# Inverse roots of the norms on GpSimd, turned tokens handed over through memory, and gate logits in four items

## The edit

The newton steps of seven of the eight norms of each kind leave VectorE; GpSimd computes (var + eps) ** -0.5 with a power and one Newton step, at S 7 and S 27. The first norm ahead of attention and the last norm ahead of the experts keep the 12 VectorE operations. XT is stored to a new array xn2T for each batch, and the shared expert loads its chunks from there and turns nothing; the row store stays for the experts. The logits are made in four items of two tiles, at S 47 to 50, and what follows them comes two steps later.

```diff
-              43: (1, "k", 4), 44: (1, "q", 5), 45: (1, "k", 5), 47: (-1, "lg", 0), 48: (-1, "lg", 1),
+              43: (1, "k", 4), 44: (1, "q", 5), 45: (1, "k", 5), 47: (-1, "lg", 0), 48: (-1, "lg", 1), 49: (-1, "lg", 2),
+              50: (-1, "lg", 3),
...
+            def store_turned(b):
+                sp.wait_ge(rot_done, done(("x2t", b, KH - 1, 1)))
+                sp.dma_start(d["xn2T"][bass.ds(b * H, H), :].rearrange("(k p) t -> p k t", p=P), XT[:]).then_inc(xt2_out, 16)
...
+                if b:
+                    store_turned(b - 1)
             store_x1(B - 1)
             store_xn2(B - 1)
+            store_turned(B - 1)
+            sp.wait_ge(xt2_out, 16 * B)
...
+            def inverse_root(n, count):
+
+                y = rstd[n]
+                pool.wait_ge(mv_ready[n], count)
+                own.inc(nc.gpsimd.tensor_scalar(spread[:], mv[n][:, :, 1], EPS, None, ALU.add))
+                own.wait(pool)
+                own.inc(nc.gpsimd.tensor_tensor(y[:], spread[:], minus_half[:], ALU.pow))
+                own.wait(pool)
+                own.inc(nc.gpsimd.tensor_tensor(refine[:], y[:], y[:], ALU.mult))
+                own.wait(pool)
+                own.inc(nc.gpsimd.tensor_tensor(refine[:], refine[:], spread[:], ALU.mult))
+                own.wait(pool)
+                own.inc(nc.gpsimd.tensor_scalar(refine[:], refine[:], -0.5, 1.5, ALU.mult, ALU.add))
+                own.wait(pool)
+                nc.gpsimd.tensor_tensor(y[:], y[:], refine[:], ALU.mult).then_inc(rstd_ready[n], 1)
...
+                if more and S == 7:
+                    inverse_root(0, b + 1)
+                if b and S == 27:
+                    inverse_root(1, b)
...
-                if more and 7 <= S <= 12:
-                    newton(0, 2 * (S - 7))
-                if prev and 26 <= S <= 31:
-                    newton(1, 2 * (S - 26))
...
-                if prev and S == 50:
+                if prev and S == 52:
                     shift_logits(b - 1)
-                if prev and S == 53:
+                if prev and S == 55:
                     finish_gates(b - 1)
...
+                    if kind == "aot" and b and h == 0 and half == 0:
+                        act.wait_ge(xt2_out, 16 * b)
...
-                        sp.wait_ge(turned_full, n - 1)
-                    sp.dma_start(XG[k % 2][:], rows("xn2", n)).then_inc(x_in[k % 2], 16)
+                        sp.wait_ge(xl_ready, n - 1)
+                    sp.dma_start(XG[k % 2][:], d["xn2T"][bass.ds(r * D, D), N * k:N * k + N].rearrange("(k p) t -> p k t", p=P)
+                                 ).then_inc(x_in[k % 2], 16)
...
+                if shared:
+                    act.wait_ge(x_in[k % 2], 16 * (r + 1))
+                    if not (isinstance(n, int) and n < 2):
+                        act.wait_ge(gu_full, KF * (n - 1))
+                    nc.scalar.copy(XH[k % 2][:], XG[k % 2][:]).then_inc(xh_ready, 1)
...
-            turn_tokens(0, 0)
+            if not shared:
+                turn_tokens(0, 0)
...
-                    if not (last and k == K - 1):
+                    if not shared and not (last and k == K - 1):
                         turn_tokens(r if k < K - 1 else r + 1, (k + 1) % K)
```

More of the change, by code:

```diff
@@ L121, in attention @@
             + [("proj", B - 1, i) for i in range(TT)] + [("x2t", B - 1, h, half) for half in range(2) for h in range(KH)]
-            + [("lg", B - 1, half) for half in range(2)])
+            + [("lg", B - 1, n) for n in range(4)])
     ORDER = HEAD + [item for V in range(-LEAD, LAST)
@@ L184, in attention @@
         nt2 = sb("nt2", [P, TT], F32)
+        minus_half = sb("minus_half", [P, TT], F32)
+        spread = sb("spread", [P, TT], F32)
+        refine = sb("refine", [P, TT], F32)
         shifted = sb("shifted", [P, TT, E], F32)
@@ L203, in attention @@
         xn2_out = sem("xn2_out")
+        xt2_out = sem("xt2_out")
         wh_ready = sem("wh_ready")
@@ L210, in attention @@
         rstd_ready = [sem(f"rstd_ready{n}") for n in range(2)]
+        mv_ready = [sem(f"mv_ready{n}") for n in range(2)]
         xn_ready = [sem(f"xn_ready{h}") for h in range(2)]
@@ L326, in _ @@
             own = Tally(pool_own)
+            own.inc(nc.gpsimd.memset(minus_half[:], -0.5))
             for n in range(2):
@@ L476, in gather_stats, with merge_stats @@
                     own.inc(nc.vector.bn_stats(stats[:, i, :], src[:, i, :]))
-            def merge_stats(n, tiles):
+            def merge_stats(n, tiles, last=False):
                 own.wait(dve)
                 for i in tiles:
-                    own.inc(nc.vector.bn_aggr(mv[n][:, i, :], stats[:, i, :]))
+                    step = nc.vector.bn_aggr(mv[n][:, i, :], stats[:, i, :])
+                    if last and i == tiles[-1]:
+                        step.then_inc(mv_ready[n], 1)
+                    else:
+                        own.inc(step)
             def newton(n, k):
@@ L529, in shift_logits @@
             def shift_logits(b):
-                dve.wait_ge(rot_done, done(("lg", b, 1)))
+                dve.wait_ge(rot_done, done(("lg", b, 3)))
                 own.inc(nc.vector.reduce_max(top[:], LG[:], AX.X))
@@ L592, in _ @@
                 if more and S in (4, 5):
-                    merge_stats(0, range(4 * (S - 4), 4 * (S - 3)))
-                if more and 7 <= S <= 12:
-                    newton(0, 2 * (S - 7) + 1)
+                    merge_stats(0, range(4 * (S - 4), 4 * (S - 3)), S == 5)
                 if prev and 21 <= S <= 24:
@@ L601, in _ @@
                         dve.wait_ge(xn2_ready[h], 2 * (b - 1))
-                    merge_stats(1, range(TT))
-                if prev and 26 <= S <= 31:
-                    newton(1, 2 * (S - 26) + 1)
-                if prev and S == 50:
+                    merge_stats(1, range(TT), True)
+                if prev and S == 52:
                     shift_logits(b - 1)
-                if prev and S == 53:
+                if prev and S == 55:
                     finish_gates(b - 1)
@@ L686, in empty @@
                 elif kind == "lg":
-                    _, b, half = item
+                    _, b, n = item
                     if b:
                         act.wait_ge(shifted_ready, b)
-                    out = nc.scalar.copy(LG[:, 4 * half:4 * half + 4, :], R[:, 0:4 * E].rearrange("p (t e) -> p t e", e=E))
+                    out = nc.scalar.copy(LG[:, 2 * n:2 * n + 2, :], R[:, 0:2 * E].rearrange("p (t e) -> p t e", e=E))
                 out.then_inc(rot_done, 1)
@@ L713, in _ @@
                     empty(item)
-                if V >= STEPS and V % STEPS == 51:
+                if V >= STEPS and V % STEPS == 53:
                     gate_powers(V // STEPS - 1)
@@ L777, in fill @@
                 elif kind == "lg":
[L778 to L781, removed]
+                    _, b, n = item
+                    pe.wait_ge(rot_done, done(("x2t", b, 1, n // 2)))
+                    for m in range(2):
+                        i = 2 * n + m
                         for h in range(KH):
@@ L882, in sem @@
             return ctx.enter_context(nc.semaphore(tag + name))
-        XG = [sb(f"XG{c}", [P, CT, D], F32) for c in range(2)]
+        XG = [sb(f"XG{c}", [P, KD, N] if shared else [P, CT, D], F32) for c in range(2)]
         XH = [sb(f"XH{c}", [P, KD, N], FR) for c in range(2)]
@@ L1107, in split_tokens @@
                 n = r * K + k
-                act.wait_ge(turned_full, n + 1)
-                nc.scalar.copy(XH[k % 2][:], turned[:, :, 0:N]).then_inc(xh_ready, 1)
+                if shared:
[3 more added lines that the diff above has]
+                    nc.scalar.copy(XH[k % 2][:], XG[k % 2][:]).then_inc(xh_ready, 1)
+                else:
+                    act.wait_ge(turned_full, n + 1)
+                    nc.scalar.copy(XH[k % 2][:], turned[:, :, 0:N]).then_inc(xh_ready, 1)
             def gelu(n, f):
@@ L1171, in split_tokens @@
                 dve.wait_ge(xh_ready, n + 1)
-                nc.vector.tensor_tensor(XL[k % 2][:], turned[:, :, 0:N], XH[k % 2][:].bitcast(F32),
-                                        ALU.subtract).then_inc(xl_ready, 1)
+                nc.vector.tensor_tensor(XL[k % 2][:], XG[k % 2][:] if shared else turned[:, :, 0:N],
+                                        XH[k % 2][:].bitcast(F32), ALU.subtract).then_inc(xl_ready, 1)
             def product(n, f):
@@ L1365, in program @@
 def program(nc, d, B):
+    d["xn2T"] = nc.dram_tensor("xn2T", (B * D, 1024), F32, kind="Internal").ap()
     with ExitStack() as ctx:
```

## The computation

```python
x = x + attention(layernorm(x))          # 16 heads of 16, rope on the last 256 tokens, softmax
h = layernorm(x)                         # (x - mean) / sqrt(var + 1e-5)
logits = einsum('bsd,ed->bse', h, gate_w)            # 16 experts
topk_w, topk_idx = top_k(softmax(logits).T, cap)     # each expert takes 128 tokens of a batch
eo = (gelu(x_tok @ Wg.T) * (x_tok @ Wu.T)) @ Wd.T * topk_w      # x_tok: the rows of h that were taken
shared = (gelu(h @ Ws_g.T) * (h @ Ws_u.T)) @ Ws_d.T             # every token
x = x + scatter_add(eo) + shared
```

## Where the time went without the edit

| | PE | PEld | DVE | ACT | POOL |
|---|---|---|---|---|---|
| busy, us | 2218.2 | 1288.6 | 1883.3 | 1561.1 | 895.3 |
| share of the span | 92% | 54% | 78% | 65% | 37% |

### Profiler output for the unedited kernel

The page is one execution under the profiler, slowest core; times in us unless marked ns, Lnnn a source line. Parts: engine busy times, 40 slices in busy tenths (PEclk is TensorE's granted clock), DMA queues, the critical chain, the costliest instruction groups (busy, mean ns, idle before and its releaser), DMA issues. The chain is left out here.

```text
span 2399.3 us, 42479 instructions
## 1 busy us (share of the span) xinstructions
PE 2218.2 (92%) x15630; PEld 1288.6 (54%) x15630; DVE 1883.3 (78%) x3505; ACT 1561.1 (65%) x3040; POOL 895.3 (37%) x1287
## 2 busy tenths in 40 slices
PE   4899999999999999999999987899997999999996
PEld 3233333333333333333343323788886888888886
DVE  4999999999999999999999994566663554555553
ACT  2499888898888898898898886333332343434332
POOL 4051362451451451542542230000004666666664
PEclk8799999999999999999999999899998999999998
DMA  4002013012022121111112111323223455454543
GB/s 112 5 25 34 17 41 69 17 48 62 16 62 50 29 63 34 34 58 34 34 43 32 34 43 38 132 87 97 79 71 104 90 112 115 87 111 109 108 94 36
DMA packets 206756, 147.81 MB, mean 62 GB/s; under 512 B 109952, under 2 KB 193792, under 8 KB 206592
## 3 DMA queue, kind: packets, MB, share of 16 engines
q1 hardware_dynamic: 182016, 112.08, 17.3%
q0 software_dynamic: 24576, 33.57, 8.1%
HBM read 78.50 MB, written 41.94 MB: 50 GB/s over the span
## 5 line engine op out<-in xcount | busy, mean ns | idle before, releaser
L515 DVE TENSOR_REDUCE sb_MX<-ring 128x1 f32<-128x512 f32 x2048 | 1281.9, 680 | 67.7 <-PE ring L800 51.5
L646 ACT ACTIVATE sb_PR<-rot 128x512 f32<-128x512 f32 x2048 | 1119.5, 608 | 145.7 <-PE rot L811 130.2
L800 PE MATMUL ring<-sb_KT,sb_QT 32*128 32x512 bf16 x2048 | 526.6, 391 | 92.3 <-DVE sb_MX L515 76.9
L822 PE MATMUL pv<-sb_PR,sb_VA 128*32 128x512 f32 x4096 | 546.5, 606 | 2.6 <-ACT sb_OT L696 0.6
L800 PEld LDWEIGHTS ring<-sb_KT,sb_QT 32*128 32x128 bf16 x2048 | 129.9, 91 | 707.4 <-DVE sb_MX L515 649.0
L811 PE MATMUL rot<-sb_QT,sb_KT 32*128 32x512 bf16 x2048 | 405.1, 386 | 0.9
L1113 ACT ACTIVATE ex_GL<-ex_gu 128x512 f32<-128x512 f32 x128 | 76.5, 597 | 348.6 <-PE ex_gu L63 346.4
L1180 DVE TENSOR_TENSOR ex_HF<-ex_GL,ex_gu 128x512 f32<-128x512 f32 x128 | 87.4, 682 | 252.0 <-ACT ex_GL L1113 252.0
L1077 POOL DMA_INDIRECT out<-ex_YS,ex_rows_out x128 | 208.9, 1632 | 44.1 <-issue 43.7
L1034 POOL TENSOR_TENSOR ex_pool_scratch<-identity 128x1 f32<-128x1 f32 x96 | 35.1, 366 | 472.4 <-POOLq L877 325.8
L61 PE MATMUL ex_gu<-ex_XH,weights_high 128*128 128x512 f32 x512 | 201.1, 393 | 2.4 <-DVE ex_XL L1172 2.4
(11 more groups left out here) (158 smaller groups left out, 4042.8 us busy)
## 6 DMA issues: line engine op xcount, KB each, us to landing
sb_XA<-x SPq DMA_DIRECT2D x8, 1024.0 KB, 5.7
sb_XR<-x SPq DMA_DIRECT2D x8, 1024.0 KB, 5.7
out<-sb_XR SPq DMA_DIRECT2D x8, 1024.0 KB, 4.6
xn<-sb_XN SPq DMA_DIRECT2D x8, 1024.0 KB, 4.4
sh_XG<-xn SPq DMA_DIRECT2D x16, 512.0 KB, 5.9
sh_X<-out SPq DMA_DIRECT2D x16, 512.0 KB, 5.2
weights<-WgT SPq DMA_DIRECT2D x16, 512.0 KB, 4.0
weights<-WuT SPq DMA_DIRECT2D x16, 512.0 KB, 6.4
```

Of the source, the lines that this page charges most:

```text
L515: nc.vector.reduce_max(MX[:, unit % 2, half, j, qt % 4:qt % 4 + 1], ring[m % RING][:], AX.X).then_inc(ring_done, 1)
L646: out = nc.scalar.activation(PR[V % P_STEPS][:, j, :], R[:], ACT.Exp, scale=0.25)
L800: nc.tensor.matmul(ring[m % RING][:], QT[g][r, P * qt:P * qt + P], KT[g][r, 512 * half:512 * half + 512], start=True, stop=True, tile_posi ...
L822: out = nc.tensor.matmul(pv_bank[head(j), :], VA[b % 2][:, kt, 4 * g + j, :], PR[V % P_STEPS][:, j, :], start=(kt == 0), stop=(kt == TT - 1))
```

## Expected

The prediction took VectorE to bound attention and a gapless TensorE the shared expert. Roots 34 us plus transposes 12 us made 46 us, with stores and logits zero: 2361 us, stated as 2363 us, range 2350 to 2386.

## On the chip

New time over old: 0.9846, so faster.

The kernel after took 2367.49 us (median of 4 runs, 2366.98 to 2370.57), the kernel before in the same session 2405.57 us (median of 4): a ratio of 0.9846, 95% interval 0.9829 to 0.9863, so about 38 us faster. The prediction was 2363 us with a range of 2350 to 2386.

The account below looks back on a forecast made before the run.

Parts of the forecast that it names:

- What sets the pace: Attention: VectorE sets the pace, busy 194.66 of 200 us; TensorE mostly waits for it to free a score bank.
- The roots, 34 us expected: Attention: one root costs VectorE about 2.7 us, fourteen 38 us; 34 us of it expected in the time.
- nine tenths of VectorE's saving: Attention: share of the roots' 38 us expected in the time, as ScalarE and TensorE have little room in single steps.
- The logits, counted as zero: Attention: four items for two cost ScalarE small copies, shorter bursts hold up the score ring less; counted zero.
- The shared expert, 12 us expected: Shared expert: TensorE runs without a gap; dropping 0.79 us of transposes in each of 15 chunks gives 12 us.
- The stores, zero expected: Each batch's 1,024 KB store: off the path except the last, perhaps 2 us, about the same back; counted zero.
- The side that did not come: Attention: GpSimd's power takes tens of microseconds, delays splitting maxima at S 28, stalls TensorE; about 2430 us, slower given 0.05.

## Review

### Why the prediction was right in its time and wrong in its terms

The predicted 2363 us is 4.5 us from the measured 2367.49 us, and that is in good part luck. The gain came from three causes of similar size, and the prediction named two of them, one of these at nearly four times its worth: it priced the roots 25 us too high, the logits 14 us and the shared expert 4 us too low, and these errors nearly cancel.

- **What sets the pace.** It said that VectorE's maxima set the pace of attention and TensorE mostly waits. That held where VectorE was held up or ran dry: those stalls went, and the last maximum came 20.7 us earlier (1448.0 to 1427.3 us). But its lead over the others is thin, which the prediction did not see. With the roots gone, 24 maxima in a row took 15.20 us for the 14.5 us that they take back to back, so VectorE now waits 0.7 us for scores where it ran small operations before.
- **The roots, 34 us expected: this term was mis-sized, and it is the step that failed.** It multiplied VectorE's busy time of a root, 2.7 us, by 14. With the roots alone moved to GpSimd the kernel took 2396.55 us for 2405.88 us, 9.3 us less, and in the trace two roots were worth 1.6 us a batch. In the trace of before a small operation is 0.16 us long, but the next instruction starts 0.07 us after it, so the 13 of a root take about 0.9 us of VectorE's time and not 2.7 us, and most of the first root's filled waits for scores, as said above. The integer operation's mean of 0.646 us was one of 0.16 us and one of 1.13 us, and that wasn't its own time either: it was held until a GpSimd subtraction of 1.27 us ended. The step with that stall fell by 0.93 us in each of six batches, more than half of the 1.6 us; the other steps around the same root gave 0.05 us, and those around the second root, where five operations a batch were held until they were 0.21 to 0.34 us long, 0.6 us. That nine tenths of VectorE's saving would show in the time was wrong too.
- **That GpSimd held it was tested.** With the root laid one step earlier the integer operation took 0.16 us, but another one of the root (1.07 us) ended with the same subtraction; with no operation of the root at that step the step fell from 3.52 to 2.51 us. Neither made the kernel faster (ratios 0.9996 and 0.9999): the first only changed which operation was held, and the second packed dependent operations into one step, which cost 0.90 us there, 0.5 us of it by another hold (0.66 us in place of 0.16 us). The Trainium skill, in "SBUF — State Buffer", section "Who interferes with whom", says that VectorE and GpSimd share a pair of SBUF ports under an exclusive lock, that an operation of VectorE with two SBUF inputs contends with a GpSimd operation that reads SBUF, that a `tensor_scalar` can do so with one input, as it can run in a mode that takes both pairs, and that reductions never do. The traces agree: the root's operations with two inputs took up to 1.07 us and its integer `tensor_scalar` 1.13 us, each ending with a GpSimd operation, while the maxima, which read PSUM, took 0.68 us beside them, and a norm's statistics, with one SBUF input, 0.42 us under a GpSimd subtraction and 0.41 us without one.
- **The logits, counted as zero: the cause that was missed.** With the logits alone in four items the kernel took 2392.26 us, 13.6 us less. TensorE made no scores during a burst: behind one that starts at 389.03 us the next scores start at 390.92 us. A burst of 16 small matmuls takes 1.96 us, and VectorE idled 0.93 us behind each of two bursts a batch, so the scores in hand last it 1.03 us; behind bursts of 1.06 us it didn't idle. With one burst of 3.74 us a batch it idled 2.71 us, again 1.03 us less than the burst. The prediction had said in half a sentence that shorter bursts hold up the score ring less, and had the idle time of the maxima before it, 4.9 us in 200 us, but took it for too small to count. 1.86 us of it stood behind the two bursts, and without them a batch was 1.6 us shorter, 11 us in seven batches.
- **The shared expert, 12 us expected: right.** The stage took 12.4 us less, from 301.5 to 289.1 us between first matmuls; with this part alone the kernel took 2389.93 us, 16.0 us less, with 12.3 to 20.2 us as its interval, and the stage 12.8 us less.
- **The stores, zero expected: right.** With the stores in place and the rest of attention as before, a batch took 175.79 us for 175.77 us, and the shared expert's first matmul came 66.4 us after the last maximum for 66.0 us.
- **The side that did not come.** The power on GpSimd takes 1.67 us, a root 3.2 us, and nothing waits for it.
- **Profile and medians.** The two profiled executions differ by 30.7 us and the medians by 38.1 us. The execution before that was profiled was among its fastest (2401.16 us, median 2405.57), and the one after was the slowest of its four (2370.57 us). Part of it is TensorE's clock at the end of attention. Between the last maximum and the shared expert's first matmul, 66.0 us before and 69.6 us after, the granted clock was 0.84 before and 0.79 after, and the last 32 matmuls of the logits took 4.04 and 6.84 us. It isn't the change: with only the root laid one step earlier this stretch had 0.80 and these matmuls took 6.84 us, and with only the logits in four items it had 0.85 and they took 3.75 us. The rest of the 7 us isn't traced to a place.

**The main cause of the measured 38 us** is thus threefold, each part shown alone: no transposes in a stage where TensorE had no gap (16.0 us, of which the trace places 12.8 us), shorter bursts of small matmuls in front of the score ring (13.6 us, 10.6 us of it at the last maximum), and the roots off VectorE (9.3 us, more than half of it by the one operation a batch that GpSimd had held). Their sum, 38.9 us, agrees with the measured gain within the noise of some 4 us in each part.

### What to carry to other kernels

Before multiplying a small operation's busy time by its count, read the timeline: what it costs a pipelined engine is how much later the next instruction starts, and an outlier in its length may be a lock or a wait and not its own work. Then ask whether the engine would only wait in that time: here much of what was taken off it came back as short waits. Where an engine works in order and feeds another through a short ring, the length of any burst laid between the feeds should stay within what the ring covers; splitting one burst in two can be worth as much as removing work. Work may be moved clear of a shared port only if nothing else of the same chain moves under it, so look at the whole chain against the other engine's operations.

### What the runs showed of the hardware that was not expected

- With bursts of 32 small matmuls (3.74 us) in attention, TensorE's granted clock fell to the lower of its two levels at the burst in five of the six batches that can be measured whole: in four for 14 to 17 us, and these were 5.1 to 6.7 us longer, in one for 3.4 us, and that was 2.1 us longer. With bursts of 16 or of 8 the middle of attention had a clock of 1.00. What decided it in one batch and not in the next isn't shown.
- VectorE starts the next instruction 0.07 us after an operation of 8 elements that takes 0.16 us, and 0.20 us after it where the next one depends on it.
- VectorE operations that read two tensors from SBUF, and an integer `tensor_scalar` that reads one, were held when they started under a GpSimd subtraction or product of two SBUF tensors, and ended 0.02 to 0.03 us after it; a norm's statistics, which read one tensor, were not held in 18 such cases.
- GpSimd's power of 8 elements a partition took 1.67 us, its multiplication of the same size 0.20 us.
